# Chunk 0: one block convolved by diagonals, copies and positive part on VectorE, last dt in the banks of y; the last norm behind the last weighing

**Profiler page.** One profiled execution on the slowest core, in us unless ns is written; L12 is line 12 of the kernel. 1 busy time (PEld: TensorE's weight loads), 2 busy tenths in 40 slices (PEclk: granted clock), 3 DMA queues, 4 the chain that ended last, 5 costly groups with the idle time before them and its releaser, 6 DMA issues.

```text
span 1879.9 us, 32394 instructions
## 1 busy us (share of the span) xinstructions
PE 1725.3 (92%) x10128; PEld 1287.1 (68%) x10128; DVE 1741.4 (93%) x2013; ACT 1611.9 (86%) x2717; POOL 1565.8 (83%) x1560
## 2 busy tenths in 40 slices
PE   7878898998999999898998989999898998989788
PEld 3556676776767677676776767677676776757677
DVE  4979999999999999999999999999999999999994
ACT  4887988989899897988989899897988989798774
POOL 2878798898989989898898989889798898988870
PEclk8999999999999999999999999999999999999999
DMA  7312214141231313223141221314123141321100
GB/s 244 124 46 106 76 57 140 41 147 46 93 110 58 135 46 135 69 75 128 35 147 57 102 95 64 124 46 148 56 79 124 35 150 54 110 82 35 57 23 23
DMA packets 82106, 165.60 MB, mean 88 GB/s; under 512 B 9857, under 2 KB 27521, under 8 KB 81938
## 3 DMA queue, kind: packets, MB, share of 16 engines
q1 hardware_dynamic: 80786, 161.43, 24.8%
q10 hardware_dynamic: 1152, 2.10, 0.3%
HBM read 87.47 MB, written 8.91 MB: 51 GB/s over the span
## 4 chain that ended last, share of the span: by engine, by line
PE 49%; ACT 17%; POOL 11%; issue 8%; DVE 7%; DVEq 0%; POOLq 0%; ACTq 0%
PE fill L528 8%; POOL dbu L1163 7%; PE ht_upper L693 7%; PE ht_lower L693 6%; DVE h L1323 6%; PE y_upper L717 6%; PE fill L602 5%; PE fill L623 5%; ACT da L1020 4%; PE fill L543 3%; ACT gt L1029 3%; PE fill L554 3%; POOL du L316 2%; POOL delta L314 2%; DVE acc L1335 1%
## 5 line engine op out<-in xcount | busy, mean ns | idle before, releaser
L1163 POOL TENSOR_TENSOR dbu<-du,brep 128x512 f32<-128x512 f32 x1024 | 1303.5, 1293 | 252.6 <-DVE h L1323 225.2
L1323 DVE TENSOR_TENSOR_SCAN h<-da,carry,dbu 128x512 f32<-128x512 f32 x960 | 1188.7, 1270 | 62.9 <-ACT da L1020 49.6
L1020 ACT ACTIVATE da<-delta,a_s 128x512 f32<-128x512 f32 x960 | 648.8, 686 | 94.7 <-DVE h L1323 88.4
L1029 ACT ACTIVATE gt<-ht_upper,ct 128x512 f32<-128x512 f32 x512 | 347.1, 678 | 79.8 <-PE ht_upper L693 67.8
L693 PE MATMUL ht_upper<-ident,h 128*128 128x128 f32 x2048 | 319.4, 279 | 53.6 <-DVE h L1323 34.0
L693 PEld LDWEIGHTS ht_upper<-ident,h 128*128 128x128 f32 x2048 | 246.8, 143 | 168.7 <-DVE h L1323 104.4
L1335 DVE SCALAR_TENSOR_TENSOR acc<-ht_lower,ct,acc 128x512 f32<-128x512 f32 x480 | 348.8, 727 | 8.1 <-PE ht_lower L693 7.8
L693 PEld LDWEIGHTS ht_lower<-ident,h 128*128 128x128 f32 x2048 | 250.6, 144 | 131.3 <-issue 71.8
L693 PE MATMUL ht_lower<-ident,h 128*128 128x128 f32 x2048 | 319.7, 280 | 17.6 <-DVE acc L1335 14.3
L717 PE MATMUL y_upper<-ident,gt 128*128 128x128 f32 x2048 | 315.7, 278 | 1.5 <-ACT gt L1029 1.5
L717 PEld LDWEIGHTS y_upper<-ident,gt 128*128 128x128 f32 x2048 | 247.1, 144 | 1.8 <-ACT gt L1029 1.8
(11 more groups left out here) (193 smaller groups left out, 1805.4 us busy)
## 6 DMA issues: line engine op xcount, KB each, us to landing
brep<-b_rows SPq DMA_DIRECT2D x127, 512.0 KB, 3.7
xs<-xin SPq DMA_DIRECT2D x242, 256.0 KB, 2.5
xr<-x SPq DMA_DIRECT2D x16, 512.0 KB, 5.5
xt_s<-x_t SPq DMA_DIRECT2D x15, 512.0 KB, 5.3
out<-xr SPq DMA_DIRECT2D x15, 512.0 KB, 2.9
win_s<-w_in SPq DMA_DIRECT2D x2, 512.0 KB, 5.0
h<-xin SPq DMA_DIRECT2D x4, 256.0 KB, 4.3
h<-xin ACTq DMA_DIRECT2D x4, 256.0 KB, 4.8
```

The costliest lines, as they stand in the source:

```text
L1020: nc.scalar.activation(dst[:, :], delta[:, par, m, :], ACT.Exp, scale=a_s[:, m, n:n + 1])\
L1029: nc.scalar.activation(gt[:, (n * UPPER + k) % GT, :], ht_upper[:, :], ACT.Copy, scale=ct[:, par, k, n:n + 1])\
L1163: nc.gpsimd.tensor_tensor(dbu[:, beat % DBU, :], du[:, par, m, :], brep[:, n // PIECE % 2, n % PIECE, :], ALU.mult).then_inc(dbu_ready, 1)
L1323: nc.vector.tensor_tensor_scan(h[:, n % 2, m, 0:T], da[beat % 2][:, :] if slot is None else da_ahead[:, slot, :], dbu[:, beat % DBU, :], c ...
```

**Old kernel.**

| | us |
|---|---|
| median of 3 runs | 1881.63 (1877.13 to 1885.87) |
| profiled execution | 1881.73, its span 1879.9 |
| PE busy | 1725.3 (92%) |
| DVE busy | 1741.4 (93%) |
| ACT busy | 1611.9 (86%) |
| POOL busy | 1565.8 (83%) |

**Computes.**

```python
x_in, res = split(x @ W_in)                        # 512 + 512 features
x_conv = silu(causal_dw_conv(x_in, conv_w, conv_b))    # 4 taps
dt, Bm, Cm = split(x_conv @ W_x, [16, 32])
delta = softplus(dt @ W_dt + b_dt)
h[t] = exp(delta[t] * A) * h[t-1] + delta[t] * Bm[t] * x_conv[t]   # 16 states
y = (sum_n h * Cm) + x_conv * D
x = layernorm(x + y * silu(res) @ W_out)
x = layernorm(x + (silu(x @ wg.T) * (x @ wu.T)) @ wd.T)
```

**Patch.** In chunk 0, block 2 is convolved without shifted copies: its four tap weights are fetched into one column each, VectorE makes four 128x128 diagonals of them, and TensorE multiplies them with xin at four offsets, ahead of the other blocks. ScalarE's copies of xin1 to xin3 move to VectorE. The banks of chunk 0 are taken in another order, so that the last two dt lie in the banks of y. The load of chunk 1's x_t is issued behind the shifts. VectorE takes the positive part of all four dt, in the instruction that adds the logarithm. TensorE goes on to the beats after dt3 when xd and the first delta are there. In the tail the last norms of chunk 14 come behind the last weighing on ScalarE, and the products of the skip path come ahead of the last turn back on TensorE.

```diff
         "norm": [29, 83], "silu": [35, 44, 45, 34], "y upper": [5, 5]}
-FIRST_FILLS = ["xin0", "xin1", "xin2", "xin3", "conv0", "conv1", "conv2", "conv3", "dtb", "dt0", "dt1", "ct", "dt2", "dt3"]
+FIRST_FILLS = ["xin0", "xin1", "xin2", "xin3", "conv2", "conv0", "conv1", "conv3", "dtb", "dt0", "dt1", "ct", "dt2", "dt3"]
 FIRST_RES = ["gate0", "gate1", "gate2", "gate3"]
+FIRST_CONVS = [2, 0, 1, 3]
+DIAGONAL = FIRST_CONVS[0]
...
         convw_s = gt[:, 1, 0:DB * GROUPS].rearrange("p (m g) -> p m g", m=DB)
+        direct_w = gt[:, 3, 0:KCONV]
+        direct_d = gt[:, 2, :].rearrange("p (k d) -> p k d", k=KCONV)
...
         first_loaded = [sem(f"first_loaded{m}") for m in range(DB)]
+        direct_loaded, direct_ready = sem("direct_loaded"), sem("direct_ready")
...
         def tap_rows(c, m, rows):
             if isinstance(c, int) and c == 0 and m:
-                return (h[rows, 0, :, 0:T], h[rows, 1, :, 0:T], dbu[rows, :, :])[m - 1]
+                return h[rows, m // 2, :, 0:T]
...
         def front_bank(c, name):
             if isinstance(c, int) and c == 0:
-                return (fill_banks + [ht_upper, ht_lower] + y_upper)[FIRST_AT[name] % FIRST_BANKS]
+                return (y_upper + fill_banks + [ht_upper, ht_lower])[FIRST_AT[name] % FIRST_BANKS]
...
         def times_u(eng, unit, c, par, m):
-            if isinstance(c, int) and c == 0:
-                eng.wait_ge(conv_raw, m + 1)
-            elif m == 0:
+            if m == 0:
...
             d = delta[:, par, m, :]
-            eng.wait_ge(relu_ready, c * DB + m + 1)
+            eng.wait_ge(relu_ready, (c - 1) * DB + m + 1)
...
             sp.dma_start(d_s[:, :], d_skip).then_inc(small_loaded, 16)
+            for m in FIRST_CONVS[1:]:
+                shift_xin(0, m)
...
             load_xt(1)
-            for m in range(DB):
-                shift_xin(0, m)
...
                     if FIRST_AT[name] >= FIRST_BANKS:
-                        s, _, count = taken[FIRST_FILLS[FIRST_AT[name] - FIRST_BANKS]]
-                        pe.wait_ge(s, count)
+                        held = FIRST_FILLS[FIRST_AT[name] - FIRST_BANKS]
+                        s, _, count = taken[held]
+                        pe.wait_ge(s, FIRST_CONVS.index(int(held[-1])) + 1 if held[:4] == "conv" else count)
...
                         continue
+                    if front and i + later == 0:
+                        return
...
                 mm.then_inc(fp_ready, 1)
-            def dt_b(c, par, m):
-                if isinstance(c, int) and c == 0:
-                    pe.wait_ge(conv_raw, m + 1)
-                elif m == 0:
+            def direct_conv():
+                wait_bank(-1, f"conv{DIAGONAL}")
+                pe.wait_ge(direct_ready, KCONV)
+                pe.wait_ge(xin_ready, DIAGONAL + 2)
+                for k in range(KCONV):
+                    mm = nc.tensor.matmul(front_bank(0, f"conv{DIAGONAL}")[:, :], direct_d[:, k, :], xin[:, DIAGONAL, k:k + T],
+                                          start=(k == 0), stop=(k == KCONV - 1))
+                mm.then_inc(fp_ready, 1)
+            def dt_b(c, par, part):
+                m = FIRST_CONVS[part] if c == 0 else part
+                if c == 0:
+                    pe.wait_ge(conv_raw, part + 1)
+                elif part == 0:
                     pe.wait_ge(u_ready, c)
-                if m == 0:
+                if part == 0:
...
                 mm = nc.tensor.matmul(front_bank(c, "dtb")[0:XD, :], wx_s[:, m, :], u[:, par, m, :],
-                                      start=(m == 0), stop=(m == DB - 1))
-                if m == DB - 1:
+                                      start=(part == 0), stop=(part == DB - 1))
+                if part == DB - 1:
...
             pe.wait_ge(diag_ready, DB)
+            direct_conv()
             conv(0, "conv0", 0)
-            for m in range(1, DB):
-                conv(0, f"conv{m}", m)
-                dt_b(0, 0, m - 1)
-            dt_b(0, 0, DB - 1)
+            dt_b(0, 0, 0)
+            conv(0, "conv1", 1)
+            dt_b(0, 0, 1)
+            conv(0, "conv3", 3)
+            dt_b(0, 0, 2)
+            dt_b(0, 0, 3)
             dt_proj(0, "dt0", 0)
+            dt_proj(0, "dt1", 1)
...
                 first_b(n)
-            dt_proj(0, "dt1", 1)
...
                 dt_proj(0, f"dt{m}", m)
-            for name in FIRST_FILLS[-FIRST_BANKS:]:
-                s, _, count = taken[name]
-                pe.wait_ge(s, count)
+            pe.wait_ge(xd_ready, 2)
+            pe.wait_ge(delta_ready, 1)
...
             steps(step)
-            for beat in range(NH):
-                turns(NCH, NCH % 2, beat, False, True)
-            def tail_turn_y(name, k):
+            def tail_skip(name, k):
...
                                      start=(m == 0), stop=False, skip_group_check=True)
+            for beat in range(NH):
+                if state_due(BACK_AT[1], NCH, beat) == (LAST, NS - 1):
+                    pe.wait_ge(h_ready, NCH * NH)
+                    for k in range(LOWER):
+                        tail_skip(f"y{UPPER + k}", k)
+                turns(NCH, NCH % 2, beat, False, True)
+            def tail_turn_y(name, k):
...
                         done = (c * DB + m) * 3
-                        if not (isinstance(c, int) and c == 0 and m < PIECE):
+                        if c:
...
                         .then_inc(w_ready, 1)
+            for g in range(GROUPS):
+                act.dma_start(direct_w[slice(g, P, GROUPS), :],
+                              conv_w.rearrange("(j k) n -> n j k", k=KCONV)[DIAGONAL * GROUPS + g],
+                              allow_slow_non_contiguous=True).then_inc(direct_loaded, 16)
...
             copy(xin[:, :, 0:HALO], xin[:, :, T:T + HALO]).then_inc(xin_ready, 1)
-            for m in range(DB):
-                read_front(0, 0, [f"xin{m}"])
+            read_front(0, 0, ["xin0"])
+            for m in FIRST_CONVS[1:]:
...
                     act.dma_start(tap_rows(0, m, slice(k, P, KCONV)), xin[:, m, k:k + T]).then_inc(first_loaded[m], 16)
-            for m in range(DB):
+            for m in FIRST_CONVS:
...
                 sums(NCH, NCH % 2, beat, False, True)
+            for beat in range(NH):
...
                         .then_inc(taps_ready, 1)
+            def first_xin(m):
+                name = f"xin{m}"
+                dve.wait_ge(fp_ready, front_filled(0, name))
+                dve.wait_ge(xin_ready, m + 1)
+                nc.vector.tensor_copy(xin[:, m, HALO:HALO + T], front_bank(0, name)[:, :]).then_inc(xin_ready, 1)
+            first_xin(1)
+            dve.wait_ge(direct_loaded, 16 * GROUPS)
+            for k in range(KCONV):
+                nc.vector.tensor_scalar(direct_d[:, k, :].rearrange("p (g j) -> p g j", g=GROUPS),
+                                        ident[:, :].rearrange("p (j g) -> p g j", g=GROUPS),
+                                        direct_w[:, k:k + 1], None, ALU.mult).then_inc(direct_ready, 1)
+            first_xin(2)
+            first_xin(3)
...
                 nc.vector.tensor_copy(row_of_b(n), ident[:, XB + n:XB + n + 1].broadcast_to([P, P])).then_inc(rows_set, 1)
-            def first_relu(m):
-                name = f"dt{m}"
-                dve.wait_ge(softplus_step, 3 * m + 1)
-                nc.vector.tensor_scalar(du[:, 0, m, :], front_bank(0, name)[:, :], 0.0, None, ALU.max)\
-                    .then_inc(relu_ready, 1)
+            def first_u(m):
+                d = delta[:, 0, m, :]
+                dve.wait_ge(softplus_step, 3 * (m + 1))
+                nc.vector.scalar_tensor_tensor(out=d, in0=front_bank(0, f"dt{m}")[:, :], scalar=0.0, in1=d,
+                                               op0=ALU.max, op1=ALU.add).then_inc(delta_ready, 1)
+                dve.wait_ge(delta_ready, m + 1)
+                dve.wait_ge(conv_raw, FIRST_CONVS.index(m) + 1)
+                nc.vector.tensor_tensor(du[:, 0, m, :], d, u[:, 0, m, :], ALU.mult).then_inc(du_ready, 1)
...
                 nc.vector.tensor_copy(brep[:, 0, n, :], da[n][:, :]).then_inc(b_loaded[0], 8)
-                first_relu(n)
-            times_u(dve, nc.vector, 0, 0, 0)
+                if n == 0:
+                    first_u(0)
             def step(i, par):
...
                     if first and beat + 1 < DB:
-                        times_u(dve, nc.vector, 0, 0, beat + 1)
+                        first_u(beat + 1)
```

**Effect.** Run time stayed within half a per cent, down by 0.22%.

| | before | after |
|---|---|---|
| median | 1881.0 us (20 runs, 1877.1 to 1885.9) | 1877.0 us (20 runs, 1874.5 to 1879.7) |
| profiled execution, span | 1881.7, 1879.9 | 1875.1, 1873.3 |

The ratio is 0.9978 (95% interval 0.9971 to 0.9985): 4.1 us faster (0.22% of 1881), between 2.8 and 5.5. A reader of two traces has to keep these 2.6 us apart from the change.

The account below looks back on a forecast made before the run. Both ends, the first and last 45 us, were taken as bound by latency chains, not an engine; 1881.6 - 2.8 - 2.0 - 1.5 = 1875.3, with a little for ScalarE's wait 1875.0 us, between 1869.5 and 1881.0.

Parts of the forecast that it names:

- The tail, forecast 1.5 us: Last weighing moved ahead of the norm, TensorE the limit: first out product at about 1841.9 instead of 1843.47, 1.5 us won.
- The time of xd, forecast 2.8 us earlier by the diagonals: Prologue: direct convolution at 14.5 to 18, before the copies land; xd at about 25 instead of 27.86, 2.8 us won.
- The third convolution read as waiting for its copies: Prologue before the change: TensorE runs the four convolutions as their shifted copies land, the third starting at 21.53.
- The softplus, forecast 2.0 us by the fourth scan: Chunk 0: less ScalarE and VectorE work, no TensorE wait for dt3; fourth scan about 2 us more ahead.
- a little: Unsized allowance for the wait of ScalarE, taking the forecast sum from 1875.3 to 1875.0 us.
- The small loads, the strongest way to slower: Start: 512 single elements delay xt and w_in, or hold the diagonals back some 8 us: about 1884; slower 0.03.
- In between nothing changes, so what is won at the ends should stay won.: Between the first and last 45 us nothing changes, so the gains of 2.8, 2.0 and 1.5 us add up.

**Why the direction was right and the chain of reasons only in part.**

The main cause of the 4.1 us: the prologue of chunk 0 is shorter, so that the fourth scan starts at 40.34 us instead of 44.42, and the tail from the last scan to the end is 1.4 us shorter (44.4 for 45.8). That is 5.5 us at the two ends, of which 4.1 arrive by the medians (interval 2.8 to 5.5). The forecast was 6.6 and its range held the time.

The 4.1 us at the fourth scan have four parts. Read from profiles and counted from ScalarE's first copy of xin, they are: TensorE's clock no longer falls there (1.2), the shifted copies of the last block are issued earlier (1.1), the softplus takes less time on ScalarE and VectorE (1.3), and the diagonals (0.5).

- **The tail, forecast 1.5 us.** Right, in mechanism and size. The last weighing waited behind a norm on ScalarE; moved ahead, the skip products are TensorE's limit, and 1.4 us are won in every profiled kernel that has this tail: the first out product starts 7.8 us behind the last scan instead of 9.3. The tail alone measured 0.9983 (0.9974 to 0.9992) of the kernel before.
- **The time of xd, forecast 2.8 us earlier by the diagonals.** It came 2.25 earlier, but the step that explained it failed: that the diagonals win because they fill the time in which the shifted copies are under way. With block 2 convolved from shifted copies again and all else of the change kept, xd was at 25.65 instead of 25.61 and the kernel at 0.9978 of before, as with them. The diagonals take 3.67 us of TensorE and start conv0 at 18.21 instead of 14.20; they use up most of the wait that they remove. What is left of them shows when xd is counted from ScalarE's first copy of xin, whose start moved between 7.98 and 8.45 from profile to profile: 17.2 us in all four profiled kernels with the diagonals, 17.7 in both without. These 0.5 us are too few for the medians to show.
- **What gave the 2.25 us instead.** One part is the granted clock, which the forecast didn't have. In both profiles of the old prologue (the kernel before, and that kernel with the new tail) it fell to 1.2 GHz at about 17 us. In the kernel before it was 0.84 of 2.4 GHz from 10 to 20 us and 0.82 from 20 to 30, and ahead of the fall TensorE had been idle for 1.20 us, busy for 1.06 and idle for 1.45. In both profiles of the old prologue with idle transposes in TensorE's gaps it stayed at 1.00, and xd came 18.8 and 18.9 us behind the first copy of xin instead of 19.5 and 19.6: 0.7 us. The new prologue kept 1.00 there in all six of its profiles, without any transposes there. The larger part, 1.1 us, goes with the last block's shifts. They were issued at 16.55 in the old prologue with transposes and at 15.00 in the new one without diagonals, and the last convolution, which waited for its copies in both, started at 23.56 and 22.36 (15.5 and 14.4 us behind the first copy of xin). The timeline of the kernel before shows what held the issue back: ScalarE issues the shifts of a block for 2.06 us (from 11.21) before it can copy the next block of xin (13.37). With these copies on VectorE the issue comes earlier. No run has this move alone. The load of chunk 1's x_t, moved behind the shifts, seems to give little: from issue to convolution it took 7.0 us with the load ahead and 7.4 with it behind.
- **The third convolution read as waiting for its copies.** It started at 21.53 when the dt product ahead of it, run at half clock in 2.08 us instead of 1.12, was done. With the clock held at 1.00 it started at 20.66, at the end of the same dt product. A matmul that starts as another ends is first to be read as behind that one, whatever was loaded beside it.
- **The softplus, forecast 2.0 us by the fourth scan.** From the start of xd to the fourth scan it took 16.56 us before and 14.73 after: 1.8. But 0.5 of it is clock again: in the kernel before with TensorE kept busy by transposes up to the products of chunk 1, twelve of these took 5.39 us instead of 7.74, and the stretch took 16.10. The other 1.3 aren't TensorE's wait for dt3: with that wait put back into the changed kernel, the fourth scan stayed at 40.40. That leaves the shorter chain of ScalarE and VectorE (and the other order of banks, which was not tried apart). The missing wait shows further on, where ScalarE had to wait 1.65 us for a product again: 0.9 us at the seventh scan (45.24 against 44.34). The forecast had counted it as "a little".
- **The small loads, the strongest way to slower.** The diagonals didn't wait for the 512 single elements, and TensorE hardly did: its first product started at 6.15 to 6.41 us in the four profiles with these loads and at 5.96 to 6.15 in the six without, 0.25 later on average. The first copy of xin started at 8.17 to 8.43 with them and at 7.98 to 8.45 without, so that no delay beyond the spread is left there. The Trainium skill, page DMA: Bandwidth & Descriptors, section Why small descriptors are slow (HBM only), names a fixed cost for each packet from HBM. The traces here allow such a cost, but it is within those 0.25 us.
- **"In between nothing changes, so what is won at the ends should stay won."** This step failed as well. The same chunk 0 without the new tail had a fourth scan 4.3 us ahead and a second chunk's xd only 1.7 us ahead, in an execution whose granted clock was 0.62 from 37 to 47 us where the changed kernel's was 0.83. Seven of its later chunks then took 112.7 to 112.9 us where 112.3 is usual; the kernel before had one such chunk in its profile, the changed kernel three. That took the changed kernel's lead from 5.0 us at the second chunk to 3.6 at the last, and it came back to 5.2, since the kernel before lost time in its last stretch. By the medians 1.4 of the 5.5 us at the ends don't arrive, though the interval just reaches 5.5.

Where these 1.4 us go on the average isn't settled. That one fall of the clock around 40 us takes them was tried and refuted: with transposes in TensorE's waits the clock stayed at 1.00 from 30 to 57 us, and the changed kernel still took 1877.7 us, from 1873.2 to 1880.1. The later chunks have falls of their own: in the kernel before TensorE sat idle for 2.65 us up to 434.4 us, and the clock was 0.55 from 434.0 to 440.8. That chunk took the usual time; the same chunk of the kernel with the new chunk 0 and the old tail, with 0.51 from 435.5 to 442.3, took 0.5 us longer. What decides which of these falls costs time was not tried. The Trainium skill, page TensorE: Matmul & The Clock Gate, section Why this matters for your kernels, advises against longer idle gaps between bursts of matmuls, since the clock falls to half behind them. The profiles agree where gaps were filled: the clock stayed at 1.00 there. They show too that unfilled gaps didn't always bring it down: the new prologue without diagonals kept 1.00 with TensorE busy for 6.64 of the 10 us from 10 to 20. Only the profiled execution of each kernel has a trace, so that the average over executions can't be read from them.

With the old tail, the new chunk 0 without its diagonals measured 0.9981 (0.9971 to 0.9992) of the kernel before, and with them, in another series, 0.9996 (0.9987 to 1.0005). The new tail alone measured 3.2 us by its ratio, of which its trace shows 1.4. Of a gain of 3 us, a single series of 11 runs says little more than its sign.

**What to carry to other kernels.**

Before a kernel gets new work to fill a wait, look for what made the wait long: here copies on an idle engine, and a clock that didn't fall, did nearly all that the diagonals seemed to do. Compare the granted clock of the same stretch in two profiles before a difference is put down to the change. Count from the first event that differs by chance (here the first copy of xin, which moved by 0.5 us) when two profiles are compared at a few tenths of a us. A gain of some us at the start of a long kernel can shrink on its way, here from 5.0 to 3.6 us in one pair of profiles; the one at the very end stood at 1.4 us in every profile.

**What the runs showed of the hardware.**

- The granted clock fell for short stretches in kernels of the same code up to that point, with different length in each profiled execution: from 37 to 47 us it was 0.83, 0.62 and 0.64 in three kernels with the same or nearly the same prologue, and the first scans after it came up to 1.9 us apart (ninth scan at 48.23 and 50.10).
- With 36 idle transposes in TensorE's waits the clock was at 1.00 from 30 to 57 us, and no scan came later by them: the fourth started at 40.38 for 40.34, the seventh at 44.35 for 44.34.
- Most chunks took 112.3 us from xd to xd and some 112.7 to 112.9, in different number in each profile: one of 13 in the kernel before, seven in the kernel with the new chunk 0 and the old tail.
- The changed kernel's runs spread over 5 us (1874.5 to 1879.7), more than the change is worth.
